# Expert stage written out tile by tile, with the low part of the hidden layer computed by GpSimd

### What is the reference?

```python
logits = tokens @ router_w.T
rw, re = top_k(softmax(logits), 2)
rw = rw / max(rw.sum(-1, keepdims=True), 1e-12)
combine = zeros((N, E)).at[arange(N)[:, None], re].set(rw)      # E = 8 experts
out = tokens
for e in range(E):
    h = gelu(tokens @ w1[e] + b1[e], approximate=False)
    y = h @ w2[e] + b2[e]
    out = out + combine[:, e:e + 1] * y
```

### Which lines change?

All five engines run the 152 tiles of the expert stage as straight code, with constant semaphore counts. The `h_lo` subtraction goes from VectorE to GpSimd, which does it ahead of the scatters of the tile before. The copies of `b1` and of the scatter indices are gone: ScalarE reads `b1` by a register and GpSimd reads `e_dest` directly. `e_x` and `e_out` have four buffers in place of two, and the scatters use three semaphores in place of two. `weights` waits for `e_first` of the tile two before, not for `e_act_done`. Residuals are loaded early for 28 groups in place of 30.

```diff
-EARLY = 30
+EARLY = 28
+XRING, ORING = 4, 4
...
+            for n in range(ETILES):
+                row = sp.value_load(etable[0:1, 1, n:n + 1], min_val=0, max_val=XROWS - S)
+                after(sp, e_used, n - XRING + 1)
+                sp.dma_start(e_x[:, n % XRING].rearrange("p j c -> p (j c)"),
+                             xs_dram[ds(row, S)].rearrange("(p j) c -> p (j c)", p=128)).then_inc(e_loaded[n % XRING], 16)
+                if n % 4 == 3 and n // 4 < EARLY:
+                    g = n // 4
+                    sp.dma_start(res_early[:, g].rearrange("p k c -> p (k c)"), res_dram[g]).then_inc(res_loaded, 16)
...
+            turn_in(0)
+            turn_in(1)
+            for n in range(ETILES):
+                first_product(n)
+                if n + 2 < ETILES:
+                    turn_in(n + 2)
+                if n:
+                    second_product(n - 1)
+            second_product(ETILES - 1)
...
-                    last = act.activation(e_act[:, u, f], ps_1[:, u, f], ACT.Gelu, bias=b1_now[:, u, f:f + 1])
+                    last = act.activation(e_act[:, u, f], ps_1[:, u, f], ACT.Gelu, bias=b1[:, f, ds(e, 1)])
...
-                dve.tensor_copy(b1_now[:, u:u + 1], b1[:, ds(e, 1)])
...
+                after(dve, e_first, n - 1)
...
-            def hidden_lo(n, u):
-                wait(dve, h_hi_done, n + 1)
-                dve.tensor_tensor(h_lo[:, u], e_act[:, u], h_hi[:, u].bitcast(F32), ALU.subtract).then_inc(h_lo_done, 1)
...
-                dve.tensor_copy(dest[:, u:u + 1], e_dest[:, ds(at, 1)])
...
+            for n in range(ETILES):
+                if n + 2 < ETILES:
+                    input_lo(n + 2)
+                    weights(n + 2)
+                if n:
+                    output(n - 1)
+            output(ETILES - 1)
...
+            def hidden_lo(n):
+
+                pool.wait_ge(h_hi_done, n + 1)
+                pool.tensor_tensor(h_lo[:, n % 2], e_act[:, n % 2], h_hi[:, n % 2].bitcast(F32),
+                                   ALU.subtract).then_inc(h_lo_done, 1)
+
+            BATCH = 16 * (S // 128)
+
+            def sent(n):
+                if n >= 0:
+                    pool.wait_ge(e_scattered[n % 3], BATCH * (n // 3 + 1))
+                    pool.sem_inc(e_sent, 1)
+
+            def send(n):
+
+                pool.wait_ge(e_out_done, n + 1)
+                for j in range(S // 128):
+                    at = e_dest[:, n, j:j + 1]
+                    pool.indirect_dma_start(out=ys_dram, out_offset=bass.IndirectOffsetOnAxis(ap=at, axis=0),
+                                            in_=e_out[:, n % ORING, j], in_offset=None).then_inc(e_scattered[n % 3], 16)
+                    if j == 0:
+                        sent(n - 2)
+
+            for n in range(ETILES):
+                hidden_lo(n)
+                if n:
+                    send(n - 1)
+            send(ETILES - 1)
```

More of the change, by code:

```diff
@@ L233, in build @@
         w2 = sbuf(ctx, "w2", [128, E, 2, CC * C], F32R)
-        b1 = sbuf(ctx, "b1", [128, E, CC])
+        b1 = sbuf(ctx, "b1", [128, CC, E])
         b2 = sbuf(ctx, "b2", [128, E, C])
@@ L274, in build @@
             with ExitStack() as r2:
-                e_x = sbuf(r2, "e_x", [128, 2, S // 128, XC])
+                e_x = sbuf(r2, "e_x", [128, XRING, S // 128, XC])
                 e_dest = sbuf(r2, "e_dest", [128, ETILES, S // 128], I32)
                 w1_now = sbuf(r2, "w1_now", [128, 2, 2, CC, C], F32R)
-                b1_now = sbuf(r2, "b1_now", [128, 2, CC])
                 e_hi = sbuf(r2, "e_hi", [128, 2, CC, S], F32R)
@@ L283, in build @@
                 h_lo = sbuf(r2, "h_lo", [128, 2, CC, S], F32R)
-                e_out = sbuf(r2, "e_out", [128, 2, S // 128, C])
-                dest = sbuf(r2, "dest", [128, 2, S // 128], I32)
+                e_out = sbuf(r2, "e_out", [128, ORING, S // 128, C])
             with ExitStack() as r2:
@@ L349, in build @@
         passed, top_dve, top_exp, zeroed, cw_hi, cw_lo = sems("passed top_dve top_exp zeroed cw_hi cw_lo")
-        e_loaded = sems("e_loaded0 e_loaded1")
+        e_loaded = sems("e_loaded0 e_loaded1 e_loaded2 e_loaded3")
         e_turned, e_hi_done, e_lo_done, e_used, w_ready, e_first, e_act_done = sems(
@@ L353, in build @@
         h_hi_done, h_lo_done, e_second, e_out_done, e_sent = sems("h_hi_done h_lo_done e_second e_out_done e_sent")
-        e_scattered = sems("e_scattered0 e_scattered1")
+        e_scattered = sems("e_scattered0 e_scattered1 e_scattered2")
         o_loaded = sems("o_loaded0 o_loaded1")
@@ L390, in build @@
             c_mv, c_nmr, c_pick, c_pos, c_ranked, c_relu, c_resd, c_routed, c_rstd, c_slotted, c_std, c_tok,
[L391 to L394, removed]
+            c_x1, o_copied, o_first, o_summed, o_turned,
+            *c_loaded, *c_stored, *o_loaded, *o_stored,
         ]
@@ L960, in _, with turn_in, first_product @@
             enter(pe, 8 * N_ENG)
-            def turn_in(n, u):
-                wait(pe, e_loaded[u], (n - u) * 8 + 16)
+            def turn_in(n):
+                pe.wait_ge(e_loaded[n % XRING], 16 * (n // XRING + 1))
+                after(pe, e_lo_done, n - 1)
                 for j in range(S // 128):
                     for c in range(CC):
-                        mm = pe.transpose(ps_x[:, u, c, j * 128:(j + 1) * 128], e_x[:, u, j, c * 128:(c + 1) * 128],
-                                          ident[:])
+                        mm = pe.transpose(ps_x[:, n % 2, c, j * 128:(j + 1) * 128],
+                                          e_x[:, n % XRING, j, c * 128:(c + 1) * 128], ident[:])
                 mm.then_inc(e_turned, 1)
-            def first_product(n, u):
-                wait(pe, e_lo_done, n + 1)
-                wait(pe, w_ready, n + 1)
+            def first_product(n):
+                u = n % 2
+                pe.wait_ge(e_lo_done, n + 1)
+                pe.wait_ge(w_ready, n + 1)
+                after(pe, e_act_done, n - 1)
                 for f in range(CC):
@@ L978, in first_product, with second_product @@
                 mm.then_inc(e_first, 1)
[L980 to L984, removed]
+            def second_product(n):
+                u = n % 2
+                e = pe.value_load(etable[0:1, 0, n:n + 1], min_val=0, max_val=E - 1)
+                pe.wait_ge(h_lo_done, n + 1)
+                after(pe, e_out_done, n - 1)
                 for j in range(S // 128):
@@ L1214, in _, with input_hi, hidden @@
             enter(act, 8 * N_ENG)
[L1216 to L1221, removed]
+            def input_hi(n):
+                act.wait_ge(e_turned, n + 1)
+                act.activation(e_hi[:, n % 2], ps_x[:, n % 2], ACT.Copy).then_inc(e_hi_done, 1)
+            def hidden(n):
+                u = n % 2
+                e = act.value_load(etable[0:1, 0, n:n + 1], min_val=0, max_val=E - 1)
+                act.wait_ge(e_first, n + 1)
                 for f in range(CC):
-                    last = act.activation(e_act[:, u, f], ps_1[:, u, f], ACT.Gelu, bias=b1_now[:, u, f:f + 1])
+                    last = act.activation(e_act[:, u, f], ps_1[:, u, f], ACT.Gelu, bias=b1[:, f, ds(e, 1)])
                 last.then_inc(e_act_done, 1)
-                wait(act, e_act_done, n + 1)
+                act.wait_ge(e_act_done, n + 1)
                 act.activation(h_hi[:, u], e_act[:, u], ACT.Copy).then_inc(h_hi_done, 1)
[L1228 to L1235, removed]
+            act.wait_ge(b_loaded, 32)
+            input_hi(0)
+            input_hi(1)
+            for n in range(ETILES):
+                hidden(n)
+                if n + 2 < ETILES:
+                    input_hi(n + 2)
             leave(act)
@@ L1257, in _ @@
             dve.memset(eps[:, 2:3], GN_EPS)
-            dve.sem_inc(e_used, 2)
             dve.sem_inc(o_summed, 2)
@@ L1636, in _, with input_lo @@
             enter(dve, 8 * N_ENG)
-            def input_lo(n, u):
-                at = at_value(dve, n)
-                wait(dve, e_hi_done, n + 1)
+            def input_lo(n):
+                u, x = n % 2, n % XRING
+                dve.wait_ge(e_hi_done, n + 1)
                 dve.tensor_tensor(e_lo[:, u], ps_x[:, u], e_hi[:, u].bitcast(F32), ALU.subtract).then_inc(e_lo_done, 1)
-                dve.scalar_tensor_tensor(out=e_dest[:, ds(at, 1)], in0=e_x[:, u:u + 1, :, MARK], scalar=erank[:, ds(at, 1)],
-                                         in1=e_x[:, u:u + 1, :, MARK + 1], op0=ALU.is_gt, op1=ALU.add).then_inc(e_used, 1)
@@ L1647, in weights @@
[L1647 to L1651, removed]
-                dve.tensor_copy(b1_now[:, u:u + 1], b1[:, ds(e, 1)])
-                dve.tensor_copy(w1_now[:, u:u + 1].rearrange("p u a c f -> p u (a c f)"),
-                                w1[:, ds(e, 1)].rearrange("p e a c -> p e (a c)")).then_inc(w_ready, 1)
-            def hidden_lo(n, u):
-                wait(dve, h_hi_done, n + 1)
-                dve.tensor_tensor(h_lo[:, u], e_act[:, u], h_hi[:, u].bitcast(F32), ALU.subtract).then_inc(h_lo_done, 1)
```

(52 more changed lines are left out.)

### What does the profiler show before the change?

One profiled execution on the slowest core, in us unless ns is written; L12 is line 12 of the kernel. 1 busy time (PEld: TensorE's weight loads), 2 busy tenths in 40 slices (PEclk: granted clock), 3 DMA queues, 4 the chain that ended last, 5 costly groups with the idle time before them and its releaser, 6 DMA issues.

```text
span 2622.4 us, 61081 instructions
## 1 busy us (share of the span) xinstructions
PE 2043.6 (78%) x20292; PEld 1916.8 (73%) x20293; DVE 1624.7 (62%) x4238; ACT 1185.8 (45%) x2441; POOL 1027.5 (39%) x1390
## 2 busy tenths in 40 slices
PE   5887699999688867999994757750899999994332
PEld 4786599999687757999994757640789999994222
DVE  3554475666555535656665867662677899885554
ACT  4654233333255623333334545430677777772111
POOL 4444012233244411222320677777455565562000
PEclk9999599999899977999995665555899999996555
DMA  4332156677433214557766898753566555555887
GB/s 120 92 88 67 50 171 159 157 182 178 114 85 91 79 37 141 163 147 170 177 147 197 275 312 280 253 181 131 171 197 201 176 158 158 152 154 194 279 283 263
DMA packets 328033, 434.93 MB, mean 166 GB/s; under 512 B 86587, under 2 KB 253115, under 8 KB 326779
## 3 DMA queue, kind: packets, MB, share of 16 engines
q1 hardware_dynamic: 273618, 315.07, 43.1%
q0 software_dynamic: 41024, 97.10, 10.7%
q10 hardware_dynamic: 13200, 20.19, 2.1%
HBM read 278.46 MB, written 159.94 MB: 167 GB/s over the span
## 4 chain that ended last, share of the span: by engine, by line
PE 49%; DMA 17%; POOL 13%; issue 9%; DVE 5%; ACT 4%; DVEq 1%; SPq 1%; POOLq 0%; ACTq 0%
PE ps_y L381 16%; PE ps L381 8%; POOL expert_in L1786 7%; DMA expert_out<-e_out,dest 7%; POOL taps L1752 6%; PE ps_o L854 6%; PE ps_a L381 5%; PE ps_b L790 5%; DMA o_y<-expert_out 3%; DMA o_acc<-res_scratch 3%; ACT g_rows L1059 2%; PE ps_f L762 2%; PE ps_o L841 1%; DMA expert_in<-c_ln,pos 1%; PE ps_x L967 1%
## 5 line engine op out<-in xcount | busy, mean ns | idle before, releaser
L381 PE MATMUL ps_y<-cat_hi,wp 128*128 128x288 f32 x2048 | 469.6, 305 | 1.8 <-DVE cat_lo L1370 1.8
L1774 POOL DMA_DIRECT2D patches<-rows_scratch x352 | 194.9, 598 | 650.8 <-PE ps_o L854 492.4
L1809 POOL DMA_INDIRECT expert_out<-e_out,dest x304 | 310.7, 1022 | 236.2 <-DMA expert_out<-e_out,dest 118.7
L1786 POOL DMA_INDIRECT expert_in<-c_ln,pos x288 | 294.9, 1024 | 188.3 <-DVE pos L1515 92.9
L381 PEld LDWEIGHTS ps_y<-cat_hi,wp 128*128 128x128 f32 x2048 | 343.2, 189 | 2.0 <-DVE cat_lo L1370 2.0
L1137 ACT ACTIVATE cat_hi<-ps_o 128x288 fp32r<-128x288 f32 (+1 forms) x576 | 199.9, 385 | 253.3 <-PE ps_o L854 164.4
L381 PE MATMUL ps_y<-cat_lo,wp 128*128 128x288 f32 x1024 | 301.5, 294 | 0.0
L1370 DVE SCALAR_TENSOR_TENSOR cat_lo<-ps_o,cat_hi 128x288 fp32r<-128x288 f32 (+1 forms) x576 | 219.1, 418 | 130.1 <-ACT cat_hi L1137 129.8
L1752 POOL TENSOR_TENSOR taps<-taps,g_rows 96x108 f32<-96x108 f32 (+1 forms) x432 | 200.8, 497 | 242.1 <-ACT g_rows L1059 238.3
L381 PE MATMUL ps<-e_hi,w_now 128*128 128x256 f32 x1216 | 243.2, 283 | 1.5 <-issue 1.2
L381 PE MATMUL ps<-w,h_hi 128*128 x1216 | 234.2, 291 | 5.1 <-DVE h_lo L1658 5.0
(11 more groups left out here) (181 smaller groups left out, 4766.6 us busy)
## 6 DMA issues: line engine op xcount, KB each, us to landing
e_x<-expert_in SPq DMA_DIRECT2D x152, 260.0 KB
o_y<-expert_out SPq DMA_DIRECT2D x48, 768.0 KB, 5.2
patches<-rows_scratch SPq DMA_DIRECT2D x160, 192.0 KB
patches<-rows_scratch SPq DMA_DIRECT2D x256, 108.0 KB
patches<-rows_scratch SPq DMA_DIRECT2D x192, 112.0 KB
x_in<-in_x SPq DMA_DIRECT2D x48, 384.0 KB, 3.3
rows_scratch<-rows_st SPq DMA_DIRECT2D x48, 384.0 KB, 3.1
y_scratch<-y_acc SPq DMA_DIRECT2D x16, 1152.0 KB, 11.6
```

The costliest lines, as they stand in the source:

```text
L381: mm = eng.matmul(out, lhs[p], rhs[q], start=start and n == 0, stop=stop and n == 2)
L1774: pool.dma_start(patch_target(s, n), patch_source(m, s, n)).then_inc(patch_pooled[s % RING], 16)
L1786: pool.indirect_dma_start(out=xs_dram, out_offset=bass.IndirectOffsetOnAxis(ap=at, axis=0), in_=c_ln[:, v, k // TT, k % TT], in_offset=Non ...
L1809: pool.indirect_dma_start(out=ys_dram, out_offset=bass.IndirectOffsetOnAxis(ap=at, axis=0), in_=e_out[:, u, j], in_offset=None).then_inc(e ...
```

### How fast was the old version?

| | |
|---|---|
| median of 3 runs | 2624.31 us (2622.85 to 2625.88) |
| profiled execution, its own time | 2624.2 us |
| its span | 2622.4 us |
| busy share of the span | PE 78%, DVE 62%, ACT 45%, POOL 39% |
| chain that ended last, by engine | PE 49%, DMA 17%, POOL 13%, issue 9%, DVE 5%, ACT 4% |
| mean DMA rate | 166 GB/s |
| expert stage, roughly | 1850 to 2380 us |

### What was predicted before the run?

GpSimd was to become the expert stage's slowest engine: +73 us there and +3 us for residuals give +76 us at 3.95 us per tile, +59 at 3.84; taken as +68, so 2692 us, range 2630 to 2735 us (8 in 10).

### Faster or slower?

Run time went up by 4.6%.

The changed kernel takes 2741.4 us (median of 8 runs, 2737.5 to 2752.4) against 2623.6 us before on the same chips (median of 8): the ratio is 1.046, with a 95% interval of 1.044 to 1.048. It is 118 us slower.

A forecast was written before the change was run, and what follows sets the result against it.

The forecast's parts named there:

- The stage is TensorE's, and the deeper rings and straight code can win back its load waits, 24 us at best: Expert stage: TensorE needs 3.31 us per tile, the stage takes 3.47; removing load waits wins at best 152 x 0.16 = 24 us.
- A 512-element subtraction costs GpSimd 1.29 us, from its own tensor_tensor on 108 and 432 elements: h_lo on GpSimd, expert stage: 419 ns for 108 elements and 1114 for 432 give 2.15 ns an element, about 1.29 us.
- the prediction's way to a faster kernel: Expert stage: GpSimd's subtraction costs some 0.7 us, TensorE stays the limit, load waits go: 2603 us; faster by over 0.2%: 0.18.
- GpSimd's own sum is 3.84 us per tile: Expert stage: two scatters with issue idle, 2.55 us, plus the subtraction, about 1.29 us, make 3.84 us per tile; +59 us total.
- With a little for semaphores and for two engines on the same memory some 3.95: Expert stage: small surcharge on GpSimd's 3.84 us; GpSimd paces at 3.95 against 3.47 us per tile, 152 tiles: +73 us.
- Two more residual groups in the last stage cost 3 us: Last stage: two residual groups of 0.393 MB move there from the expert stage, with DMA at 287 GB/s: +3 us.
- The waits for earlier scatters, and the third semaphore that relaxes them, are worth nothing once GpSimd paces; the loads hide: Expert stage: with GpSimd slowest, relaxing waits for earlier scatters gains nothing, and tile and residual loads hide behind GpSimd.

### Why the prediction got the direction right and the size wrong

The main cause: moving the `h_lo` subtraction to GpSimd makes GpSimd the slowest engine of the expert stage, and makes it and VectorE hold each other up. With the subtraction put back on VectorE alone, and all else of the change kept, the kernel took 2594.3 us; with it on GpSimd, 2741.4 us. The 147 us have two halves: 73 us for GpSimd's own work per tile, and 74 us for the two engines stopping each other (2667.2 us without, 2741.4 us with it). These two figures are uncertain by some 4 us. The prediction had the first and lost the second: it forecast 2692 us, 68 us slower, in a range up to 2735 us, and the measured loss was 118 us.

**The stage is TensorE's, and the deeper rings and straight code can win back its load waits, 24 us at best. The right mechanism, sized a little low.** That part alone, with the subtraction on VectorE, measured 2594.3 us against 2624.6 us before, 30 us less. Its TensorE was busy for 50.00 of 50 us, and the tile fell from 3.48 to 3.30 us (497.8 us from the first scatter to the last, over 151). TensorE's weight loads and matmuls waited 18.4 and 10.9 us for the loaded rows in the kernel before, and not at all here. How the 30 us divide between straight code, rings and later residual loads wasn't tried.

**A 512-element subtraction costs GpSimd 1.29 us, from its own tensor_tensor on 108 and 432 elements. Right.** It measured 1.284 us, and 0.76 us for 256 elements; the prediction's way to a faster kernel needed 0.7 us for 512. The Trainium skill, "GPSIMD Engine Reference", § Engine selection, has elementwise work with two inputs about twice as slow on GpSimd as on VectorE. The trace agrees: 1284 ns against 683 ns, 1.9 times.

**GpSimd's own sum is 3.84 us per tile. Nearly right, a little high.** Undisturbed, it measured 3.76 us: 1.28 for the subtraction, 0.17 and 0.30 of issue idle, 0.99 and 1.02 for the scatters. The prediction took 1.022 us for each scatter, a mean over some that were disturbed (0.97 us by the median), and 0.25 us of issue idle for each, where a tile here has 0.47 for both: 0.03 us from either. With nothing in GpSimd's way (`e_out` moved ahead of VectorE's other work, and the copy of the weights left out) the kernel took 2667.2 us. That is 73 us above the one with the subtraction on VectorE. Its mean tile, 3.79 us from the first scatter to the last, gives 152 x (3.79 - 3.30) = 74 us.

**"With a little for semaphores and for two engines on the same memory some 3.95." This is the step that failed.** The allowance was 0.11 us per tile; the tile measured 4.27 us, 0.51 above the bare 3.76 and 0.48 above the 3.79 of the kernel with nothing in GpSimd's way. 152 x 0.48 = 73 us, and the runs give 2741.4 - 2667.2 = 74 us. GpSimd waits for the same semaphores in the kernel of 3.79 us, so they aren't what makes the difference. VectorE computes the scatter slots, `e_dest`, on two columns in 0.21 us; when this meets the subtraction on GpSimd, it takes 1.5 us and ends within 0.03 us of it. `e_out` stands behind it and comes late, and GpSimd itself waits 1.5 us for `e_out` in every third tile. The prediction gave the sharing a small, smooth surcharge. What these runs show is a stop for the rest of the other engine's instruction, and where it lands in the order decides its price. The first three of four more measurements tell it apart from a late `h_lo` or TensorE's order; the fourth agrees with it, but shows less:
- With `e_dest` behind `e_out` but the copy of the weights still ahead, the copy was held instead (1.37 to 1.93 us), and the time stayed, 2744.2 us.
- With `e_out` ahead of both, GpSimd's wait was gone: 2714.4 us, 4.08 us per tile.
- The 0.32 us left were the copy holding GpSimd's first scatter of each tile, 1.33 us in place of 0.99. Without the copy, too: 2667.2 us, 3.79 us per tile.
- With only half of the subtraction on GpSimd, its bare sum, 3.2 us, is under TensorE's, and the kernel still took 2684.0 us, as GpSimd waited 0.64 us per tile for `e_out`. Held copies account for at most a quarter of that wait; the rest isn't explained.

The Trainium skill, "SBUF — State Buffer", § Who interferes with whom, has VectorE and GpSimd share one pair of ports as an exclusive lock: a VectorE instruction that reads two operands from SBUF blocks against a GpSimd one that reads SBUF, and so does a copy in a two-port mode. The trace agrees in what is held: `e_dest` (two SBUF operands) and the copy are, and `e_out`, of whose operands one is in PSUM, takes 0.68 to 0.69 us with and without `h_lo` beside it. In which mode the copy ran, no run shows.

**Two more residual groups in the last stage cost 3 us. Too much.** From its first load to the end, that stage takes 233.5 us before, 234.2 us after, and 231.9 us in the kernel with the subtraction on VectorE. The differences are under 2 us either way, so no 3 us show.

**The waits for earlier scatters, and the third semaphore that relaxes them, are worth nothing once GpSimd paces; the loads hide. Right for the loads, not shown for the scatters.** In the changed kernel neither GpSimd's waits for earlier scatters, 118.7 us before, nor TensorE's waits for loads show inside the stage. But with loops, two buffers and two semaphores kept and the subtraction on GpSimd, the profile still puts 38.7 us of GpSimd's idle time down to earlier scatters, though TensorE waits for GpSimd's subtraction there as well. So the deeper rings and the third semaphore probably were worth something; they weren't tried alone.

That the move costs by itself shows in the old kernel too. With loops and pairs of buffers kept and the subtraction alone moved, it took 2818.5 us, 198 us above before; there a two-column copy stood right ahead of `e_out` and was held in 25 of 42 tiles. The changed kernel does better than that by 77 us, and the profiles put 70 us of that on GpSimd's idle time ahead of its scatters: 42 us less waiting for `e_out` (118.9 to 76.7), 39 us less for earlier scatters, and 11 us more of issue. That the missing copy gave the first and the rings the second fits, but wasn't tried.

### What carries over to other kernels?

Before work moves to GpSimd, add up what it already does per tile, issue idle included, at the undisturbed duration: 2.48 us of two scatters and their gaps plus 1.28 us is more than TensorE's 3.3 us, whatever room GpSimd's busy share (39%) suggests. Then list VectorE's instructions that read two SBUF operands or copy SBUF to SBUF, since here both kinds were stopped until the end of a GpSimd instruction, even one of 0.21 us, and look at what stands behind them in the order. Where such a meeting can't be avoided, the result that GpSimd waits for goes ahead of them: here that order alone was worth 27 us. And a change of several parts is taken apart: all of this one but the move was a gain of 30 us, hidden by a loss of 147.

### What did the runs show of the hardware that was not expected?

- A VectorE instruction on two columns, 0.21 us alone, took 1.5 us beside GpSimd's tensor_tensor and ended within 0.05 us of it. A copy between SBUF tiles (0.69 us alone) took 1.37 to 1.93 us and ended 0.56 us after it, as if it had then run most of its own time. The two-column instruction's record started 0.20 to 0.26 us before that of the GpSimd instruction. A VectorE instruction with one operand in PSUM wasn't held.
- It goes both ways: a 0.68 us copy on VectorE that fell on GpSimd's scatter made that 1.33 us in place of 0.99. Not every such meeting costs: in the changed kernel, scatters stayed at 0.99 us where the copy started 0.70 us or more into them. Against a scatter, the two-column instruction lost nothing (0.21 us).
- Three engines with fixed durations settled into a pattern that repeats every three tiles: 3.78, 3.74 and 5.28 us. The median shows 3.78 us, and misses 0.49 us of the loss of 0.79 us per tile; the mean over many tiles, 4.27 us, shows it.
